# Kernel on 8 cores: the beginning reordered, high parts of the value groups first, weight splits on two engines

### What is the reference?

```python
x = x + layernorm(attention(layernorm(x), w_qkv, w_out))
x = x + layernorm(experts(layernorm(x), ...))        # 3 of 15 experts, one shared

def attention(x, w_qkv, w_out):
    qu, ku, vu, q, k, v = split(x @ w_qkv)           # 8 heads of 128 each; q, qu scaled
    qk, quku = q @ k.T, qu @ ku.T                    # per head, 512 x 512
    qk = where(causal, qk, -inf)
    la = where(causal, 0, sigmoid(quku))
    su = la @ vu                                     # per block of 128 keys
    p  = softmax(qk - silu(su))
    return concat_heads(p @ v) @ w_out
```

### What does the change do?

TensorE's list at the beginning is reordered. Of value groups 0 to 3 the high x high passes come first and the other two of each follow, and these wait for the low parts only there. The weight transposes stand in pairs between value groups 5, 6, 7 and the products. Value group 8 goes behind the first lookahead logits. Value groups 3 and 6 and products 2 and 3 use other banks. The high part of the `vu` weights is made in halves by ScalarE and VectorE, the low part by VectorE alone (GpSimd had a half), and the whole turned input `xn_t` is copied out of PSUM by ScalarE in two pieces, where GpSimd added high and low. There are fewer keep-warm matmuls on zeros: 3, 2, 1 in place of 7, 3, 3. The lists of ScalarE and VectorE follow the new order.

```diff
@@ -265,7 +265,7 @@
         b_rows, b_pt = bank[4:6], bank[6:8]
 
         N_VALUES = 16
-        VALUE_BANK = [0, 2, 3, 0, 1, 0, 1, 0, 7, 0, 4, 5, 1, 7, 6, 0]
+        VALUE_BANK = [0, 2, 3, 6, 1, 0, 3, 0, 7, 0, 4, 5, 1, 7, 6, 0]
         VALUES_V = [1, 3, 5, 7] + list(range(8, 15))
         VALUES_A = [0, 2, 4, 6, 15]
         XT_BANK = [b_q, b_pt[1]]
@@ -279,19 +279,16 @@
 
             return (k % 4, k // 4) if k < 8 else (k % 8 // 2, k % 2)
 
-        def columns(half, part=None):
-
-            if part is None:
-                return slice(half * 512, half * 512 + 512)
-            return slice(half * 512 + part * 256, half * 512 + part * 256 + 256)
+        def columns(half):
+            return slice(half * 512, half * 512 + 512)
 
         def value_bank(k):
             return bank[VALUE_BANK[k]]
 
         names = """zeros_made pads_made cw_padded x_loaded wo_loaded ffn_loaded rb_loaded consts_made stored
-            wt_made wt_moved_a wt_moved_v prod_made prod_hi prod_lo wu_hi_made wu_lo_v wu_lo_p w1_hi_made w1_lo_made
+            wt_made wt_moved_a wt_moved_v prod_made prod_hi prod_lo wu_hi_made wu_hi_v wu_lo_made w1_hi_made w1_lo_made
             mid_made silu_zeroed b1_made b1_moved
-            xn_ready xt_made xhi_made xlo_made xt_whole val_made val_hi val_moved_a val_moved_v
+            xn_ready xt_made xhi_made xlo_made xt_moved val_made val_hi val_moved_a val_moved_v
             q_made u_made qhi_made qlo_made u_moved uhi_made quku_made tanh_la la_made su_made tanh_made silu_made silu_masked
             row_made row_maxed row_exped inv_made row_normed pt_made pt_hi pt_moved att_made att_moved atok_made
             stats_made mv_made var_made rstd_made att_normed x1_ready x1n_ready yt_made yhi_made ylo_made y_joined
@@ -345,11 +342,11 @@
         ov = out.rearrange("(t p) d -> p t d", p=P)
         order = ["qu", "ku", "q", "k", "v"]
         products = [("mu", 0, 1), ("mq", 2, 3), ("wv", 4, None)]
-        PRODUCT_BANK = [2, 3, 2, 3, 6, 7]
+        PRODUCT_BANK = [2, 3, 0, 1, 6, 7]
         prod_dst = dict(mu=(mu_hi, mu_lo), mq=(mq_hi, mq_lo), wv=(wv_hi, wv_lo))
         N_CONSTS = 8
         N_NORMS = 4 * len(HALVES)
-        WARM_UP, KEEP_WARM = 9, (7, 3, 3)
+        WARM_UP, KEEP_WARM = 9, (3, 2, 1)
 
 
         @block.sync
@@ -487,20 +484,8 @@
                 pool.wait_ge(s["ffn_normed"], 1)
                 g.tensor_tensor(result[:, lo:hi, :], normed[:, lo:hi, :], x1[:, lo:hi, :], ALU.add).then_inc(s["result_ready"], 1)
 
-            def value_weights_low(half):
-
-                c = columns(half, 1)
-
-                pool.wait_ge(s["wu_hi_made"], half + 1)
-                g.tensor_tensor(wu_lo[:, c], w_raw["vu"][:, c], wu_hi[:, c].bitcast(F32), ALU.subtract).then_inc(s["wu_lo_p"], 1)
-
             for lo, hi in HALVES:
                 inverse_root(lo, hi)
-            value_weights_low(0)
-            value_weights_low(1)
-
-            pool.wait_ge(s["xlo_made"], 2)
-            g.tensor_tensor(xn_t[:, :], xn_hi[:, :].bitcast(F32), xn_lo[:, :].bitcast(F32), ALU.add).then_inc(s["xt_whole"], 1)
 
             pool.wait_ge(s["prod_made"], 2 * len(products))
             g.memset(silu_zeros, 0.0).then_inc(s["silu_zeroed"], 1)
@@ -539,13 +524,6 @@
                 before = [n for n in range(k) if VALUE_BANK[n] == VALUE_BANK[k]]
                 if before:
                     wait_values(before[-1])
-                if k in (0, 2):
-
-                    pe.wait_ge(s["xlo_made"], k // 2 + 1)
-                if k in (0, 4):
-
-                    pe.wait_ge(s["wu_lo_v"], k // 4 + 1)
-                    pe.wait_ge(s["wu_lo_p"], k // 4 + 1)
                 if k == 8:
 
                     pe.wait_ge(s["prod_lo"], 2 * len(products))
@@ -555,11 +533,36 @@
                 if k == 14:
 
                     pe.wait_ge(s["b1_moved"], 1)
-                hi, lo = ((wu_hi, wu_lo), (wv_hi, wv_lo))[k // 8]
                 t, half = value_place(k)
                 c = columns(half)
-                mm3(value_bank(k)[:, :], xn_hi[:, tile(t)], xn_lo[:, tile(t)], hi[:, c], lo[:, c])\
-                    .then_inc(s["val_made"], 1)
+                if k < 8:
+                    value_high(k)
+                    value_rest(k)
+                else:
+                    mm3(value_bank(k)[:, :], xn_hi[:, tile(t)], xn_lo[:, tile(t)], wv_hi[:, c], wv_lo[:, c])\
+                        .then_inc(s["val_made"], 1)
+
+            def value_high(k):
+
+                t, half = value_place(k)
+
+                pe.wait_ge(s["xhi_made"], t // HALF_TILES + 1)
+                if value_bank(k) in XT_BANK:
+                    pe.wait_ge(s["xt_moved"], XT_BANK.index(value_bank(k)) + 1)
+                pe.wait_ge(s["wu_hi_made"], half + 1)
+                pe.wait_ge(s["wu_hi_v"], half + 1)
+                mm(value_bank(k)[:, :], xn_hi[:, tile(t)], wu_hi[:, columns(half)], start=True, stop=False)
+
+            def value_rest(k):
+
+                t, half = value_place(k)
+                c = columns(half)
+
+                pe.wait_ge(s["xlo_made"], t // HALF_TILES + 1)
+                mm(value_bank(k)[:, :], xn_lo[:, tile(t)], wu_hi[:, c], start=False, stop=False)
+
+                pe.wait_ge(s["wu_lo_made"], half + 1)
+                mm(value_bank(k)[:, :], xn_hi[:, tile(t)], wu_lo[:, c], start=False, stop=True).then_inc(s["val_made"], 1)
 
             def wait_values(k):
 
@@ -820,6 +823,10 @@
                 if k >= 4:
 
                     pe.wait_ge(s["wt_moved_a" if k % 2 == 0 else "wt_moved_v"], (k - 4) // 2 + 1)
+                elif 4 + k in VALUE_BANK[:8]:
+                    wait_values(VALUE_BANK.index(4 + k))
+                if bank[4 + k % 4] is XT_BANK[1]:
+                    pe.wait_ge(s["xt_moved"], 2)
                 for n in range(4):
                     c = (half * 4 + n) * D
                     last = nc.tensor.transpose(bank[4 + k % 4][:, tile(n)], w_raw[order[m]][:, c:c + D], ident[:, :])
@@ -833,11 +840,8 @@
                 pe.wait_ge(s["wt_moved_v" if half else "wt_moved_a"], (left if right is None else right) + 1)
                 if right is None:
                     pe.wait_ge(s["wo_loaded"], 16)
-                if k < 2:
-                    wait_values(VALUE_BANK.index(PRODUCT_BANK[k]))
-                elif k < 4:
-
-                    pe.wait_ge(s["prod_lo"], k - 1)
+                if k < 4:
+                    wait_values(max(n for n in range(8) if VALUE_BANK[n] == PRODUCT_BANK[k]))
                 for n in range(4):
                     h = half * 4 + n
                     rhs = wo_raw[:, h, :] if right is None else w_t[:, right, h * D:(h + 1) * D]
@@ -864,36 +868,39 @@
                 last.then_inc(s["xt_made"], 1)
             warm(KEEP_WARM[2])
             for k in range(4):
-                value_group(k)
+                value_high(k)
             for k in range(4):
-                turn_weights(k)
+                value_rest(k)
             value_group(4)
+            value_group(5)
+            turn_weights(0)
+            turn_weights(1)
+            value_group(6)
+            turn_weights(2)
+            turn_weights(3)
+            value_group(7)
+            turn_weights(4)
+            turn_weights(5)
             multiply_weights(0)
-            value_group(5)
+            turn_weights(6)
             multiply_weights(1)
-            for k in range(4, 8):
-                turn_weights(k)
-            value_group(6)
+            turn_weights(7)
             multiply_weights(2)
             multiply_weights(3)
             turn_weights(8)
             turn_weights(9)
-            value_group(7)
+
+            pe.wait_ge(s["prod_lo"], 2)
+            project_u(0)
             multiply_weights(4)
             multiply_weights(5)
 
-
-            pe.wait_ge(s["prod_lo"], 3)
-            project_u(0)
-            wait_values(6)
-
             pe.wait_ge(s["prod_lo"], 4)
             project_q(0)
-            value_group(8)
-
-            pe.wait_ge(s["xt_whole"], 1)
+
+            pe.wait_ge(s["xt_moved"], len(HALVES))
             lookahead_logits(0)
-            for k in range(9, 12):
+            for k in range(8, 12):
                 value_group(k)
 
             wait_values(6)
@@ -1110,7 +1117,8 @@
             def value_weights_high(half):
 
                 act.wait_ge(s["w_vu_right" if half else "w_vu"], 16)
-                a(wu_hi[:, columns(half)], w_raw["vu"][:, columns(half)], ACT.Copy).then_inc(s["wu_hi_made"], 1)
+                c = slice(half * 512, half * 512 + 256)
+                a(wu_hi[:, c], w_raw["vu"][:, c], ACT.Copy).then_inc(s["wu_hi_made"], 1)
 
             def turned_high(n):
                 t = tile(*HALVES[n])
@@ -1118,29 +1126,38 @@
                 act.wait_ge(s["xt_made"], n + 1)
                 a(xn_hi[:, t], XT_BANK[n][:, t], ACT.Copy).then_inc(s["xhi_made"], 1)
 
+            def turned_whole(n):
+                t = tile(*HALVES[n])
+
+                act.wait_ge(s["xt_made"], n + 1)
+
```

(50 more changed lines are left out.)

### What does the profiler show before the change?

One profiled execution on the slowest core, in us unless ns is written; L12 is line 12 of the kernel. 1 busy time (PEld: TensorE's weight loads), 2 busy tenths in 40 slices (PEclk: granted clock), 3 DMA queues, 4 the chain that ended last, 5 costly groups with the idle time before them and its releaser, 6 DMA issues.

```text
span 128.5 us, 2667 instructions; the slowest of 8 cores (127.6 to 128.5 us)
## 1 busy us (share of the span) xinstructions
PE 122.3 (95%) x923; PEld 115.8 (90%) x923; DVE 94.1 (73%) x315; ACT 88.8 (69%) x234; POOL 52.7 (41%) x87
## 2 busy tenths in 40 slices
PE   6999999999999999999999999999999999999950
PEld 6997899978889999999999989998999999999940
DVE  0755474756896989586887799899773688974893
ACT  3055566478698899889895885965958865796610
POOL 6436000260234647375647474526600374239300
PEclk9999999999999999999999999999999999999999
DMA  3899995290000000000000000000000000000001
GB/s 92 166 195 337 310 304 151 69 266 1 5 5 0 0 0 5 0 0 0 3 5 0 0 0 3 5 0 0 3 0 5 0 0 0 0 5 17 26 0 41
DMA packets 7661, 6.49 MB, mean 50 GB/s; under 512 B 576, under 2 KB 6752, under 8 KB 7648
## 3 DMA queue, kind: packets, MB, share of 16 engines
q1 hardware_dynamic: 7504, 6.26, 18.1%
q10 hardware_dynamic: 144, 0.07, 0.2%
HBM read 6.06 MB, written 0.26 MB: 49 GB/s over the span
## 4 chain that ended last, share of the span: by engine, by line
PE 81%; DMA 8%; DVE 5%; SPq 1%; issue 1%; ACT 1%; DVEq 0%
PE bank L534 15%; PE bank L536 14%; PE bank L535 14%; PE bank L796 10%; DMA vp_mid<-in_w_qkv 8%; PE bank L633 7%; PE bank L602 6%; PE bank L844 4%; PE bank L825 3%; PE bank L649 2%; PE bank L590 1%; PE bank L612 1%; DVE late L1449 1%; DVE work L1276 1%; PE bank L758 1%
## 5 line engine op out<-in xcount | busy, mean ns | idle before, releaser
L438 POOL TENSOR_SCALAR work<-work,row_inv 128x512 f32<-128x512 f32 (+3 forms) x32 | 17.0, 537 | 16.8 <-DVE row_inv L1284 16.8
L972 ACT ACTIVATE work<-work,neg_max 128x512 f32<-128x512 f32 (+3 forms) x32 | 17.7, 555 | 8.3 <-DVE neg_max L1276 8.3
L1046 ACT ACTIVATE vu<-bank,b 128x256 f32<-128x256 f32 x32 | 14.1, 475 | 3.9 <-PE bank L536 3.9
L796 PE MATMUL bank<-w,vu 128*128 128x128 f32 x116 | 16.5, 277 | 0.0
L1276 DVE CUSTOM_DVE_ANT_0 work<-bank,work 128x512 f32<-128x512 f32 (+3 forms) x32 | 14.9, 481 | 1.8 <-POOL work L429 1.5
L796 PEld LDWEIGHTS bank<-w,vu 128*128 128x128 f32 x116 | 14.6, 191 | 0.2
L1449 DVE SCALAR_TENSOR_TENSOR late<-bank,qu_t,late 128x128 f32<-128x128 f32 x40 | 11.2, 342 | 2.7 <-PE bank L796 2.5
L1220 DVE TENSOR_TENSOR p_lo<-bank,p_hi 128x384 fp32r<-128x384 f32 (+2 forms) x26 | 12.2, 491 | 1.1 <-ACT p_hi L984 1.0
L423 POOL TENSOR_TENSOR rstd<-var_eps,half_power 128x2 f32<-128x2 f32 x7 | 4.9, 705 | 17.3 <-DVE var_eps L1194 17.0
L633 PE MATMUL bank<-ident,work 128*128 128x128 f32 x80 | 11.7, 275 | 0.0
L984 ACT ACTIVATE p_hi<-bank 128x384 fp32r<-128x384 f32 (+2 forms) x26 | 10.8, 455 | 0.5 <-PE bank L633 0.3
(11 more groups left out here) (177 smaller groups left out, 375.6 us busy)
## 6 DMA issues: line engine op xcount, KB each, us to landing
w<-in_w_qkv SPq DMA_DIRECT2D x2, 512.0 KB, 10.9
late<-in_eW SPq DMA_DIRECT2D x1, 960.0 KB
w<-in_eW SPq DMA_DIRECT2D x1, 960.0 KB
work<-in_w_qkv SPq DMA_DIRECT2D x2, 256.0 KB, 6.5
work<-in_w_qkv SPq DMA_DIRECT2D x1, 512.0 KB, 9.4
vp_mid<-in_w_qkv SPq DMA_DIRECT2D x1, 512.0 KB, 10.3
vp_last<-in_w_qkv SPq DMA_DIRECT2D x1, 512.0 KB, 11.0
late<-in_w_out SPq DMA_DIRECT2D x1, 512.0 KB, 11.4
```

Of the source, the lines that this page charges most:

```text
L438: g.tensor_scalar(probs(u, c), probs(u, c), row_inv[:, c:c + 1], 1.0, ALU.mult, ALU.mult).then_inc(s["row_normed"], 1)
L796: last = mm(YE_BANK[k % len(YE_BANK)][:, tile(t)], hidden[:, e, tile(t)], w2[:, e, :], start=True, stop=True)
L972: a(probs(u, c), probs(u, c), ACT.Exp, bias=neg_max[:, c:c + 1], scale=-1.0, accum_out=row_sum[:, c:c + 1]).then_inc(s["row_exped"], 1)
L1046: a(hidden[:, e, 0:w], HID_BANK[k % len(HID_BANK)][:, 0:w], ACT.Relu, bias=b1[:, e:e + 1]).then_inc(s["hid_ready"], 1)
```

### How fast was the old version?

| | before |
|---|---|
| time, median of 2 | 130.59 us (130.57 to 130.6) |
| the profiled execution, its own time | 130.22 us |
| its span, slowest core | 128.5 us (cores: 127.6 to 128.5) |
| granted TensorE clock, by core | 0.991 to 1.000 |
| TensorE busy | 122.3 us, 95% of the span |
| VectorE, ScalarE, GpSimd busy | 94.1, 88.8, 52.7 us |
| chain that ended last | PE 81%, DMA 8%, DVE 5% |

### What happened to the run time?

New time over old: 1.105, so slower.

The changed kernel takes 144.13 us in the median of 11 runs (143.77 to 145.29), the kernel before 130.79 us (median of 10). The ratio is 1.105, 95% interval 1.1023 to 1.1077: slower by 10.5%. Of the 10 runs of the kernel before, 4 took 145.15 to 145.73 us too; the ratio leaves them out (the other six have a median of 130.53 us), while no run of the changed kernel was faster than 143.77 us.

What follows compares the result with a forecast made beforehand. TensorE was taken to bound the kernel, so only its idle time up to 27 us could go: four pieces, about 1.4 us, less 0.2 us for tighter waits, the clock staying full. Predicted 129.4 us, range 128.8 to 130.6 us.

Steps and rivals of the forecast that it cites:

- TensorE bounds the kernel: Where the change acts: TensorE busy 13.91 of 14.00 us from 13 to 27 us, 72.8 of 73.0 us from 27 to 100 us.
- The four pieces of idle time: TensorE's idle time up to 27 us, all that can be removed: about 1.4 us in sum, before 0.2 us taken off.
- The first piece: Value groups start near 8.35 us in place of 8.88 us, since high passes need only the high part: 0.5 us earlier.
- The second: Transposes waited 0.34 us for the qu weights at 11.78 us; behind six value groups they come near 12.6 us.
- The waits of the weight loads of 0.34, 0.44 and 0.45 us: Waits for qu weights, ku weights and the low part of wv (about 0.2 us of 0.45 truly idle), all to go.
- Behind 27 us TensorE has no gap in which the gain could vanish: From 27 us until the end, TensorE has no idle gap that could swallow the gain of the earlier part.
- The step that failed: TensorE idles before its first transposes, clock halves over part of the value groups: up to 5 us more; slower chance 0.04.

### Why was the prediction wrong?

The prediction was 129.4 us (128.8 to 130.6), a change within 2% with a chance of 0.93, and it took 144.13 us.

The main cause: the change cut the keep-warm matmuls, which run on zeros while TensorE waits for its input, from 7, 3, 3 to 3, 2, 1 (ahead of the first transposes, ahead of the second, ahead of the value groups). With them gone the granted TensorE clock goes down to 0.81 of 2.4 GHz (1.95 GHz) at 11.8 to 12.7 us, on most pairs of cores, and stays there to the end. With the first count alone put back to 7 the changed kernel took 129.72 us, beside 144.06 us without; 2 of 5 executions still had a fall, where all 6 had one. With all three put back it took 130.16 us on the same chip (3 of 10). With the counts alone cut, the kernel before took 145.45 us in place of 130.39 us (6 of 6 executions with a fall, in place of 2 of 13). So the counts decide how often the clock falls, not whether it can: the kernel before itself took 144 us or more in 9 of 48 executions, which its two runs known beforehand (130.57 and 130.60 us) did not show.

Point by point:

- "TensorE bounds the kernel": right, and it is why the clock matters so much. The kernel has some 115 us left at 12.5 us. Cores that fell took 141.6 to 142.3 us where their neighbours at full clock took 127.0 and 127.1 us in the same execution: 15 us, 13% of 115 us. The clock alone, 1 / 0.81, would give 23%. The 13% is an average over work that slowed differently. These are rows of a core that fell and of one that did not (cores 4 and 6 of that execution of the unedited changed kernel):

```profile
12.81 0.43 PE L562 MATMUL bank<-wu_hi,xn_lo 128*128 128x512 f32 x1
13.08 0.43 PE L565 MATMUL bank<-wu_lo,xn_hi 128*128 128x512 f32 x1
...
23.41 2.31 PE L848 MATMUL bank<-late,work 128*128 128x128 f32 x16
```

```profile
13.34 0.40 PE L562 MATMUL bank<-wu_hi,xn_lo 128*128 128x512 f32 x1
13.57 0.40 PE L565 MATMUL bank<-wu_lo,xn_hi 128*128 128x512 f32 x1
...
22.44 1.95 PE L848 MATMUL bank<-late,work 128*128 128x128 f32 x16
```

The split passes of 512 columns are 0.262 us apart at the low clock and 0.230 us at the full one, by the median of their starts on these two cores: 14%. The float32 matmuls of 128 columns (line 848) are 0.134 and 0.112 us apart: 20%. At the low clock a pass of 512 columns thus takes one cycle of 1.95 GHz for each column (512 / 1.95 = 263 ns); at the full clock the same would be 512 / 2.4 = 213 ns, and what keeps it at 230 ns, no run shows.

- The four pieces of idle time: the total was right, the pieces were not all. On cores that kept their clock the changed kernel took 126.8 us in the mean of 12, and the kernel before beside it 128.1 us in the mean of 100: 1.3 us less, and 1.2 us was the forecast. The first piece, the earlier start of the value groups, was forecast at 0.5 us; by core they started at 7.3 to 8.1 us, in the mean of eight 1.0 us earlier than before (8.3 to 9.0 us). About half of it was had by cutting the keep-warm matmuls: with the first count back at 7 the mean start is 0.5 us earlier than before (one execution of each kernel). The second, 0.34 us for the qu weights, was read from TensorE's weight loads. The matmuls themselves lost less there:

```profile
11.49 0.39 PE L536 MATMUL bank<-wu_hi,xn_hi 128*128 128x512 f32 x1
11.79 1.09 PE L825 MATMUL bank<-ident,work 128*128 128x128 f32 x8
13.08 1.09 PE L825 MATMUL bank<-ident,vp_mid 128*128 128x128 f32 x8 [0.20 <-DMA vp_mid<-in_w_qkv]
```

The transposes at 11.79 us start 0.30 us after the last pass, and a pass takes 0.23 us of that: 0.07 us lost. The waits of the weight loads of 0.34, 0.44 and 0.45 us are gone in the kernel after.

- "Behind 27 us TensorE has no gap in which the gain could vanish": right about gaps. But a gain of idle time is worth nothing if the work after it takes 13% longer.
- The step that failed: "fewer keep-warm matmuls ... the granted clock falls to one half over part of the value groups ... some 132 us", with a chance of 0.04, and the sum of 129.4 us put the cost of the clock at nothing. It named the right part of the change, but the wrong fall. TensorE did not go to 1.2 GHz in the value groups; their passes ran at full pace, 0.23 us apart, until 12 us. The fall came 4.2 to 5.2 us behind the first of them, to a level in between, for the whole rest of the kernel. So its price was 15 us on each core that fell and not 5 us at most, and it hit each of 18 executions. The forecast carried the granted clock of 1.00, read from one execution of the kernel before, over to the changed kernel.

The Trainium skill states, in "TensorE: Matmul & The Clock Gate", Part 1, that there is a third level: a peak-current limit takes a die on which three cores run dense matmuls to 13/16 of the clock (1.95 GHz) and holds it while the load lasts. The level and the holding agree with the trace: 0.81, from 12.5 us to the end of the matmuls. Where it says that the whole die falls, the runs differ: cores 0 and 1 fell, or 2 and 3, or 4 and 5, or 6 and 7, or several of these pairs, always both cores of one, and the other pair of the die often stayed at full clock (cores 4 and 5 at 0.827 and 0.826, cores 6 and 7 at 0.990 and 0.997 in one execution). And dense work of all eight cores does not always bring it here: the kernel before keeps TensorE 95% busy on the slowest of its eight cores and took 130 to 132 us in 39 of 48 executions. The same part of the Trainium skill says that operands of all zeros do not trip the limit. This fits the zeros as a harmless filler, but no run here put real data in their place.

What was not separated: whether it is the idle time ahead of the first transposes that counts, or the smaller number of matmuls ahead of the value groups. The kernels with 3, 2, 1 have both. A core's own idle time does not decide: in the profiled execution of the changed kernel, where all eight cores fell, it was from nothing (cores 0 and 6) to 1.05 us (core 7), and in the kernel before with the small counts the core with the longest, 1.12 us, kept its clock. The part of the row of value passes stays open as well. With the transposes put ahead of value groups 4 and 5, so that TensorE pauses behind the twelfth pass, and with eight matmuls on zeros there, the clock mostly stayed up despite the small counts (3 and 1 of 40 pairs fell). But the unedited kernel was not run on that chip, and the kernel before with the small counts has its row cut at twelve passes too and fell in 6 of 6 executions on the other. The chip is an untested rival for these two kernels. That the keep-warm counts decide how often the clock falls, on one chip and with all else equal, is shown; that a step in current from idle to dense work is the reason is only argued.

The other parts of the change are worth a little. With the first count back at 7 the ratio to the kernel before is 0.9936 (0.9913 to 0.9959), 0.8 us of 130.4 us; with all three back it was 0.9939 on one chip and 0.9976 on the other.

### What carries over to other kernels?

In a kernel bound by TensorE on all cores, look at the granted clock of every core and every execution before anything else, and treat matmuls on zeros at the beginning as a part that carries weight: with 4 of them put back the median was 14 us lower here. Do not take them out together with other edits; a change that saves 1 us of idle time can make frequent a fall of the clock that costs 13% of everything behind it. Take more than two runs of the kernel before: a fall in one execution of five need not show in two. When the time grows by a tenth and no wait grows, divide the pace of equal matmuls of the two traces (0.26 / 0.23) before looking at the order of the work.

### What did the runs show of the hardware that was not expected?

- The fall to 0.81 comes early or, as a rule, not at all. In the three kept traces that have one (14 cores) it lies between 11.8 and 13.7 us, 4.2 to 5.3 us behind the first value pass. The other executions have a mean clock and a span for each core, and nearly all that fell have 0.81 to 0.84, as these do. The exceptions among 111 executions: one of the kernel before in which cores 4 and 5 had a mean clock of 0.87 and 0.88 and took 138 us, so that they fell later, and three with one core at 0.98.
- Cores fall below 0.9 by pairs, in every one of the 111 executions. The pairs that fall differ from one execution to the next: with the small counts in the kernel before, pairs 0/1, 2/3, 4/5 and 6/7 fell 3, 2, 2 and 1 times in six executions.
- A clock of 0.81 costs 13% and not 23% of the time here: split passes of 512 columns went from 0.230 to 0.262 us apart (14%), float32 matmuls of 128 columns from 0.112 to 0.134 us (20%).
- The very first matmuls on zeros run at half the pace of the later ones, while the clock column already says 1.00. With the first count alone back at 7, on the slowest core, they start 0.21 us apart, and 0.11 us apart from 7.4 us on. The trace has no entry of the clock before 7.3 us, so the 1.00 ahead of it is not a measurement. In all kept traces and on all cores the first entry comes between 4.0 and 7.3 us, and the full pace is there ahead of the first value pass. The rows of that core, from the half pace (7 records in a microsecond) to the full one:

```profile
5.00:6.00 1.00, 1.00 (x7) 1.00 (x7) 0.95 (x6) 0.00 (x0) 0.90 (x2) 1.00 0.96 240
6.00:7.00 1.00, 1.00 (x6) 1.00 (x6) 0.81 (x4) 0.00 (x0) 0.50 (x1) 1.00 1.04 244
7.00:8.00 1.00, 1.00 (x10) 1.00 (x9) 0.34 (x2) 0.00 (x0) 0.00 (x0) 1.00 1.01 164
```
